# Dynamic time warping spread over 128 partitions, with a walk back of one operation per row

## The diff under test

Each batch element now lies on eight partitions with ten rows each (8 x 10 rows for 77, three of them padding). The 16 DMAs that place the distances are issued by two engines instead of one. VectorE makes all rows of costs in eight passes of ten rows, all partitions at once; between passes a matmul with a shift matrix hands the last row of a part to the next partition. A pass repeats on all partitions; the part whose turn it is gets its valid rows. The directions are worked out for all rows in one go, and one long scan gives, for every cell, the column at which the path leaves the row. The walk back is then one operation with a summed output per row, in eight passes with a matmul between them. The table of exits goes back to row layout by 16 DMAs, issued ahead of the walk in the program. The path is made from two comparisons per batch element. The distance matmuls take the squares of four elements at once, and the constants grow by 536 columns (five new tables).

```diff
+PARTS = P // B
+ROWS = -(-CTX // PARTS)
...
+    out["place"] = np.tile(np.arange(2 * T, dtype=np.float32), (P, 1))
+    out["next_part"] = ((t[None, :] == t[:, None] + 1) & (t[None, :] % PARTS != 0)).astype(np.float32)
+    out["last_part"] = ((t[None, :] == t[:, None] - 1) & (t[:, None] % PARTS != 0)).astype(np.float32)
+    out["part"] = (t[:, None] % PARTS == np.arange(PARTS)[None, :]).astype(np.float32)
+    out["batch_of_part"] = (t[:, None] // PARTS == np.arange(B)[None, :]).astype(np.float32)
...
+                act.wait_ge(S["rest_cleared"], 1)
+                for b in range(B // 2 + 1, B, 2):
+                    act.dma_start(d[parts(b)], dist[:, b]).then_inc(S["act_moved"], 16)
+                act.wait_ge(S["exits_ready"], 2)
+                for b in range(1, B, 2):
+                    act.dma_start(by_row[:, b], exits[parts(b)]).then_inc(S["act_by_row"], 16)
...
+                for b in [b for b in range(B) if b < B // 2 or b % 2 == 0]:
+                    sp.wait_ge(S["rooted"], b // GROUP + 1)
+                    sp.dma_start(d[parts(b)], dist[:, b]).then_inc(S["sp_moved"], 16)
...
+                for b in range(0, B, 2):
+                    sp.dma_start(by_row[:, b], exits[parts(b)]).then_inc(S["sp_by_row"], 16)
...
+                    pe.matmul(p_d[0:CTX, g % 2], half[:], sq[:, g % 2], start=True, stop=False)
+                    for j in range(GROUP):
+                        last = pe.matmul(p_d[0:CTX, g % 2, j], K["ctxT"][:, GROUP * g + j], XT[:, GROUP * g + j], start=False, stop=j == GROUP - 1)
+                    last.then_inc(S["dist_ready"], 1)
+                for k in range(1, PARTS):
+                    pe.wait_ge(S["row_ready"], (ROWS + 1) * k - 1)
+                    pe.matmul(p_s[:, 0:J], K["next_part"], R[:, ROWS, 1:J + 1], start=True, stop=True).then_inc(S["edge_turned"], 1)
+                for k in range(1, PARTS):
+                    pe.wait_ge(S["stepped"], (ROWS + 1) * k - 1)
+                    pe.matmul(p_s[:, 0:1], K["last_part"], state[:, 0:1], start=True, stop=True).then_inc(S["state_turned"], 1)
...
+                for k in range(PARTS):
+                    if k:
+                        dve.wait_ge(S["edge_turned"], k)
+                        dve.tensor_tensor(R[:, 0, 1:J + 1], p_s[:, 0:J], edge[:], ALU.add).then_inc(S["row_ready"], 1)
+                    for n in range(ROWS):
+                        wait(dve, S["row_ready"], (ROWS + 1) * k + n)
+                        dve.tensor_tensor(above[:, n % 2], R[:, n, 0:J], R[:, n, 1:J + 1], ALU.min).then_inc(S["best_ready"], 1)
+                        dve.wait_ge(S["best_ready"], ROWS * k + n + 1)
+                        dve.tensor_tensor_scan(R[:, n + 1, 1:J + 1], above[:, n % 2], d[:, n], BIG, ALU.min,
+                                               ALU.add).then_inc(S["row_ready"], 1)
...
+                dve.tensor_tensor(left[:], before[:, :, 0:J], before[:, :, 1:J + 1], ALU.min).then_inc(S["seen_left"], 1)
+                dve.tensor_tensor(gone[:], before[:, :, 0:J], before[:, :, 1:J + 1], ALU.is_le).then_inc(S["seen_diagonal"], 1)
...
+                dve.tensor_tensor(left[:], this[:, :, 0:J], left[:], ALU.is_lt).then_inc(S["seen_left"], 1)
...
+                dve.scalar_tensor_tensor(gone[:], gone[:], -1.0, two_j, ALU.mult, ALU.add).then_inc(S["gone_ready"], 1)
...
+                dve.scalar_tensor_tensor(gone[:], left[:], 0.0, gone[:], ALU.is_equal, ALU.mult).then_inc(S["gone_masked"], 1)
...
+                dve.tensor_tensor_scan(exits[:].rearrange(flat), left[:].rearrange(flat), gone[:].rearrange(flat), 0.0,
+                                       ALU.mult, ALU.add).then_inc(S["exits_ready"], 1)
...
+                for k in range(PARTS):
+                    if k:
+                        dve.wait_ge(S["state_turned"], k)
+                        dve.tensor_tensor(state[:, ROWS:ROWS + 1], p_s[:, 0:1], end[:, 0:1], ALU.add).then_inc(S["stepped"], 1)
+                    for n in reversed(range(ROWS)):
+                        wait(dve, S["stepped"], (ROWS + 1) * k + ROWS - 1 - n)
+                        dve.scalar_tensor_tensor(hit[:, n % 2].rearrange("p (j a) -> p j a", a=2), place, state[:, n + 1:n + 2],
+                                                 bcast(exits[:, n], 2, 2), ALU.is_equal, ALU.mult,
+                                                 accum_out=state[:, n:n + 1]).then_inc(S["stepped"], 1)
...
+                for b in range(B + 1):
+                    if b < B:
+                        dve.tensor_scalar(path[:, b], by_row[:, b], turned[:, 0, b:b + 1], None, ALU.is_equal).then_inc(S["same"], 1)
+                    if b:
+                        dve.wait_ge(S["same"], b)
+                        dve.scalar_tensor_tensor(path[:, b - 1], place[0:IP, :, 0], turned[:, 1, b - 1:b], path[:, b - 1],
+                                                 ALU.is_le, ALU.mult).then_inc(S["on_path"], 1)
+                for g in range(GROUPS):
+                    dve.wait_ge(S["expanded"], GROUP * g + GROUP)
+                    dve.tensor_tensor(X[:, group(g)], X[:, group(g)], p_x[:, g], ALU.add)
```

More of the change, by code:

```diff
@@ L2598, in l3_xattn @@
     I, J = CTX, T
-    UNROLL = 4
-    TRIPS = (I - 1) // UNROLL
-    assert TRIPS * UNROLL == I - 1
+    IP = PARTS * ROWS
+    LAST = I - ROWS * (PARTS - 1)
     with Stage(nc) as s:
[L2603 to L2721, removed]
-                            f.turn(n)
-                            for j in range(UNROLL):
-                                f.count(above(R1[:, n, j], 1 - j % 2))
-                                f.count(goes_left(R1[:, n, j], d0[:, n, j], j % 2))
-                                f.count(compare(R0[:, n, j], j % 2))
-                                f.until(2)
-                                f.count(cost(R2[:, n, j], d1[:, n, j], 1 - j % 2))
-                                f.until(1)
-                                f.count(goes_diagonal(w0[:, n, j], d0[:, n, j], j % 2))
-                                f.count(goes_up(w0[:, n, j], d0[:, n, j], j % 2))
-                                f.until(2)
-                        c.link(goes_left(R[:, I], wl[:, I - 1], (I - 1) % 2))
-                        c.link(compare(R[:, I - 1], 0))
-                        c.link(goes_diagonal(W[:, I - 1], wl[:, I - 1], 0))
-                        c.link(goes_up(W[:, I - 1], wl[:, I - 1], 0))
-                        dve.memset(taken[:], 0.0)
-                        c.link(dve.memset(inflow[:], 0.0))
-                        c.link(dve.memset(inflow[:, J - 1:J], 1.0))
-                        def row_back(j):
-                            return dve.tensor_tensor_scan(on_row[:, j, ::-1], left_row[:, j, J:0:-1], inflow[:, ::-1], 0.0,
-                                                          ALU.mult, ALU.add)
-                        dve.engine_nop().then_inc(chosen, 1)
-                        dve.wait_ge(left_copied, 1)
-                        row_back(0).then_inc(row_ready, 1)
-                        k = Chain(dve, back, 2)
-                        with dve.Fori(0, TRIPS) as n:
-                            for j in range(UNROLL):
-                                m = n * UNROLL + j
-                                k.turn(m)
-                                dve.wait_ge(row_stored, 1 + m)
-                                dve.wait_ge(left_copied, m + 2)
-                                wait(dve, row_ready, 1 + m + 1, alone=passed)
-                                k.link(dve.tensor_tensor(taken[:, :, 0:J], bcast(on_row[:, j % 2], 1, 2),
-                                                         w_trips[:, TRIPS - 1 - n, UNROLL - 1 - j], ALU.mult))
-                                k.link(dve.tensor_tensor(inflow[:], taken[:, 0, 1:J + 1], taken[:, 1, 0:J], ALU.add))
-                                row_back(1 - j % 2).then_inc(row_ready, 1)
-                    @block.scalar
-                    def _(act):
-                        act.wait_ge(chosen, 1)
-                        act.sem_inc(row_ready, 1)
-                        act.sem_inc(row_stored, 1)
-                        act.copy(left_row[:, 0], lf[:, I - 1]).then_inc(left_copied, 1)
-                        with act.Fori(0, TRIPS) as n:
-                            for j in range(UNROLL):
-                                act.wait_ge(row_ready, 1 + n * UNROLL + j)
-                                act.copy(left_row[:, 1 - j % 2], l_trips[:, TRIPS - 1 - n, UNROLL - 1 - j]).then_inc(left_copied, 1)
-                    @block.gpsimd
-                    def _(pool):
-                        pool.wait_ge(row_ready, 1 + 1)
-                        pool.tensor_copy(on[:, I - 1], on_row[:, 0]).then_inc(row_stored, 1)
-                        with pool.Fori(0, TRIPS) as n:
-                            for j in range(UNROLL):
-                                wait(pool, row_ready, 1 + n * UNROLL + (j + 2), alone=passed)
```

(164 more changed lines are left out.)

## The computation

```python
def _L3_xattn_ref(teacher_features, student_features):     # (16, 77, 128), (16, 128, 128)
    def _pairwise_euclidean(a, b):
        aa = jnp.sum(a * a, axis=-1)[:, None]
        bb = jnp.sum(b * b, axis=-1)[None, :]
        return jnp.sqrt(jnp.maximum(aa + bb - 2.0 * (a @ b.T), 0.0))
    def _dtw_cost(D):
        row0 = jnp.cumsum(D[0])
        def row_step(prev_row, d_row):
            first = d_row[0] + prev_row[0]
            def col_step(left, inp):
                d_ij, up, diag = inp
                r = d_ij + jnp.minimum(jnp.minimum(up, left), diag)
                return (r, r)
            ...
    def _backtrack(R, T1, T2):
        # from (T1 - 1, T2 - 1): argmin of [diagonal, up, left], T1 + T2 - 1 steps
        ...
    def _align_one(small, large):
        D = _pairwise_euclidean(small, large)
        R = _dtw_cost(D)
        i_idx, j_idx, valid = _backtrack(R, T_small, T_large)
        contrib = small[i_idx] * valid[:, None]
        return jnp.zeros((T_large, d)).at[j_idx].add(contrib)
    return jax.vmap(_align_one)(teacher_features, student_features)
...
x = x + _L3_xattn_ref(ctx_1024, _layernorm(x, axis=-1))
x = x + _L3_ffn_ref(_layernorm(x, axis=-1), ...)
```

## Where the time went without the edit

| | before |
|---|---|
| median of 3 runs | 3050.1 us (3047.4 to 3053.62) |
| the profiled execution | 3050.91 us, span 3049.1 us |
| busy PE / PEld | 1957.6 us (64%) / 1430.8 us (47%) |
| busy DVE | 1835.4 us (60%), 2945 instructions |
| busy ACT / POOL | 958.1 us (31%) / 942.8 us (31%) |
| mean granted TensorE clock | 0.755 |

### Profiler output for the unedited kernel

How to read it: one execution, slowest core, us unless ns; L and a number is a source line. 1 busy time by engine, 2 the same in 40 slices (tenths; PEclk the granted TensorE clock), 3 DMA queues, 4 the chain that set the end, 5 groups by cost and what they waited for, 6 DMA issues and landing times. The chain is left out here.

```text
span 3049.1 us, 35178 instructions
## 1 busy us (share of the span) xinstructions
PE 1957.6 (64%) x12113; PEld 1430.8 (47%) x12113; DVE 1835.4 (60%) x2945; ACT 958.1 (31%) x1502; POOL 942.8 (31%) x719
## 2 busy tenths in 40 slices
PE   5947879778689674899993436654843342000898
PEld 3533468544568532789981124333531031000787
DVE  4753554345364599565555368994259954974554
ACT  3533332234233340211102247773242121011332
POOL 2204323332133282110102246772107830022233
PEclk9958989899779887798886655555875566555799
DMA  1000000000000000000000000001000002001000
GB/s 57 2 2 1 1 16 22 10 1 1 5 22 22 6 0 0 1 1 1 0 1 0 0 6 1 1 1 56 1 3 0 0 7 9 0 0 8 17 27 25
DMA packets 42403, 25.46 MB, mean 8 GB/s; under 512 B 13384, under 2 KB 40587, under 8 KB 42123
## 3 DMA queue, kind: packets, MB, share of 16 engines
q1 hardware_dynamic: 41008, 22.81, 3.3%
q10 hardware_dynamic: 1243, 0.63, 0.1%
HBM read 21.12 MB, written 1.05 MB: 7 GB/s over the span
## 5 line engine op out<-in xcount | busy, mean ns | idle before, releaser
L1929 POOL TENSOR_TENSOR x_residual<-x_residual,gated 128x512 f32<-128x512 f32 x112 | 147.2, 1314 | 346.6 <-DVE gated L1867 315.0
L1789 PEld LDWEIGHTS p_out<-w_out,hidden 128*128 128x128 f32 x1792 | 216.5, 191 | 11.7 <-issue 4.0
L1789 PE MATMUL p_out<-w_out,hidden 128*128 128x128 f32 x1792 | 217.2, 275 | 0.0
L964 DVE TENSOR_REDUCE row_max<-p_scores 128x8 f32<-128x1024 f32 x96 | 113.0, 1219 | 158.1 <-PE p_scores L890 158.1
L1453 DVE TENSOR_REDUCE excess_and_count<-excess_and_sign 128x32 f32<-128x2496 f32 x64 | 175.8, 2747 | 35.8 <-ACT excess_and_sign L1501 35.2
L2798 PE MATMUL p_expanded<-context,path 77*128 77x128 f32 x32 | 7.2, 425 | 273.1 <-PEq L185 273.1
L1325 POOL TENSOR_TENSOR over_threshold<-over_threshold,threshold_step 128x1232 f32<-128x1232 f32 x64 | 143.8, 2247 | 95.5 <-DVE threshold_step L1457 95.5
L1010 ACT ACTIVATE probs_transposed<-p_scoresT 128x512 f32<-128x512 f32 x192 | 110.3, 602 | 197.2 <-PE p_scoresT L898 197.2
L1891 DVE SCALAR_TENSOR_TENSOR hidden<-p_mul,b_mul,activated 128x512 f32<-128x512 f32 x144 | 106.4, 749 | 94.4 <-ACT activated L1847 69.2
L301 PE MATMUL ln_transposed<-constants,x_normed 128*128 128x128 f32 x224 | 50.9, 421 | 161.1 <-DVE x_normed L281 161.1
L1847 ACT ACTIVATE activated<-p_in,b_in 128x512 f32<-128x512 f32 x144 | 97.3, 687 | 178.9 <-PE p_in L205 170.5
(11 more groups left out here) (559 smaller groups left out, 5472.0 us busy)
## 6 DMA issues: line engine op xcount, KB each, us to landing
constants<-in_constants SPq DMA_DIRECT2D x1, 2247.0 KB
w_in_and_mul<-in_L_ffn_w SPq DMA_DIRECT2D x16, 128.0 KB, 2.2
w_in_and_mul<-in_L_ffn_W SPq DMA_DIRECT2D x16, 128.0 KB, 2.2
w_in<-in_L_ffn_w SPq DMA_DIRECT2D x8, 256.0 KB, 5.8
w_out<-in_L_ffn_w SPq DMA_DIRECT2D x8, 256.0 KB, 6.2
w_in_and_mul<-in_L_ffn_rw SPq DMA_DIRECT2D x16, 128.0 KB, 2.1
w_out<-in_L_ffn_w SPq DMA_DIRECT2D x8, 128.0 KB, 2.3
w_out<-in_L_ffn_Wo SPq DMA_DIRECT2D x8, 128.0 KB, 2.2
```

The lines of the kernel that those rows point to most:

```text
L964: dve.tensor_reduce(top[:, n % 2, 8 * half:8 * half + 8], p_s[:, 2 * half:2 * half + 2].rearrange("p r h k -> p (r h) k"), AX.X, ALU.max). ...
L1789: last = pe.matmul(py[:, u % 2, t], hid[:, u % 2, c, t * P:(t + 1) * P], wo[:, e % 2, c], start=c == 0, stop=c == NC - 1)
L1929: pool.tensor_tensor(part, part, gated[:, u % 2], ALU.add).then_inc(S["added"], 1)
```

## Expected

The stage was taken as one serial chain with TensorE idle, so savings there leave the total. Terms: -8 - 38 + 10 - 67 - 19 = -122 us, with 2 us for constants -120, so 2930 us, range 2908 to 2954.

## Measured

Faster: a run takes 4.4% less time than it did.

| | before | after |
|---|---|---|
| median | 3049.73 us (3047.4 to 3053.62, 4 runs) | 2916.52 us (2910.43 to 2919.72, 4 runs) |
| ratio | | 0.956, 95% interval [0.954, 0.958] |
| the profiled execution | 3050.91 us, span 3049.1 us | 2910.43 us, span 2908.6 us |
| busy DVE | 1835.4 us | 1763.9 us |
| granted clock | 0.755 | 0.771 |

What follows compares the result with a forecast made beforehand.

Steps and rivals of the forecast that it cites:

- one serial chain: Whole stage: one serial chain with TensorE idle, so a microsecond saved there should leave the total.
- The term for the forward pass: Forward loop: only a dependent minimum and scan per row, plus seven hand-overs; 108 us becomes 70, minus 38.
- the directions for the whole table: After the forward rows: five passes over 1280 columns take 7 us and the scan about 3, plus 10.
- The term for the walk: Walk back: one operation with summed output per row, 40 us, plus hand-overs, 8; 115 us becomes 48, minus 67.
- the placement of the distances: Before the first minimum: two issuing engines and an earlier last group bring data 8 us sooner, between 0 and 14.
- The end of the stage: After the walk: path DMAs (25 us) leave; comparisons 8, states 2, expansion and adds from 8 to 4; minus 19.
- The constants: Kernel start: the larger constants table costs about 2 us.
- The case for a slower kernel: Forward and backward steps: each takes 0.53 us longer through late semaphore or sum, giving back 127 us, 3057 us; slower 0.02.

## Review

### Why the prediction was right

The forecast was 2930 us with a range of 2908 to 2954; the kernel takes 2916.5 us against 3049.7, a gain of 133 us where 120 were reckoned.

**The main cause.** The stage is one serial chain on VectorE, and the change makes the chain shorter: 295.9 us become 162.1, and the stage after it still takes 219.5 us, so all of it reaches the end. The largest part is the walk back, 113.3 us to 48.1, half of the gain. It is shorter because a row is now one operation and the read of its sum (0.53 us) where it was three dependent operations, and not mainly because two helper engines left the chain. With the three operations kept and the copies of ScalarE and GpSimd removed, the old walk took 92.3 us and the kernel 3030.9. So 21 us of the walk's gain is the waits on the helpers and the turns of the loop, which was unrolled in that kernel, and 44 us the single operation.

**The term for the forward pass was right.** It was said that a row keeps only a dependent minimum and scan, that 80 rows and seven hand-overs make 70 us, and that the directions for the whole table add 10. They took 71.1 and 10.4. Two small errors cancelled: a row is 0.785 us instead of 0.75, since both operations cost 0.02 us more on 128 partitions, and a hand-over adds 1.2 us instead of 1.5. Why this pays: a row of the old loop took 1.38 us (77 minima start between 2572.5 and 2677.3), of which the dependent minimum and scan account for 0.75, so each of the four extra operations added about 0.16, the loop's own pauses included. When two comparisons went back into the new loop, a row grew from 0.785 to 1.06 us, 0.14 for each, and the kernel to 2936.1 us.

**The term for the walk was right.** 80 rows of 0.50 us and seven hand-overs of 1.1 us, 48 us in all, were forecast; 0.53 and 0.87 were measured, 48.1 us together. The summed output is a second instruction of 0.08 us in the trace. The Trainium skill ("VectorE: DVE Perf Modes", the section on two Vector instructions with no wait between them) says that an operation which writes out its accumulator is two instructions; this trace agrees, with 80 reads beside the 80 operations.

**The step that was mis-sized is the placement of the distances.** It was put at 8 us less, between 0 and 14, on the ground of two issuing engines and an earlier last group. It came to 18.7, outside its own bounds, and this is most of why the gain was 133 us and not 120. It has three parts.

- The first DMA is issued 3.5 us earlier, 8.1 us after the layernorm instead of 11.6. TensorE starts on the distances 1.5 us after the layernorm instead of 4.1, since it no longer waits for a scaling on GpSimd.
- From the first issue to the last packet the copies take 10.9 us instead of 22.1, and the forecast had no term for their new destination. With the changed kernel issuing all 16 from one queue they took 12.6 us; with the kernel before issuing from two queues, 17.6. So 7 to 9.5 of these 11.2 us come from the shape of the copy: each DMA now writes ten rows to each of eight partitions, where it wrote 77 rows into one. In the kernel before, the packets went on for 8.9 us after the last issue; in the changed kernel it is about 2.
- From the last packet to the first minimum it is 1.3 us instead of 5.2: a barrier between two blocks and four memsets stood there and are gone. The forecast counted them as time of the copies. This part, 3.9 us, is read from the two traces; no run takes it out alone.

It is not that more DMA engines share a copy. The Trainium skill ("DMA: Bandwidth & Descriptors", on why a DMA increments its semaphore by 16) says that a copy uses the largest number of engines up to 16 that divides the slowest dimension of both sides, dimensions of size 1 left out; that gives 11 for the old copy and 8 for the new one. The packets agree: 1408 are 16 times 77 + 11 before and 16 times 80 + 8 after, and the packets under 512 bytes are 176 and 128, or 16 times 11 and 8. By engines alone the new copy would be the slower one. With four destination partitions per DMA there were 1344 packets, 16 times 80 + 4, and the copies still took only 12.0 us. Why the old form is slow stays open: it writes into a single partition, more engines meet there, and its rows lie 516 bytes apart where those of the new tile lie 512 apart. Between the old form and the new the three change together in every run.

**The end of the stage gained 22.9 us instead of 19.** The path DMAs left the chain as forecast. The new end was reckoned at 14 us (2 for the states, 8 for 32 comparisons, 4 for the expansion and the adds) and took 12.2: 1.4 for the states, 7.4 for the comparisons, and 3.4 for the adds and the barrier, since the expansion's matmuls ran beside the comparisons. The old end was 35 us rather than the 33 reckoned.

**The constants** cost 0.8 us at the start (landed at 15.8 instead of 15.0 us), where 2 were reckoned. The case for a slower kernel, 0.53 us more for each of the 240 dependent steps, did not arise: the dependent gaps stayed at 0.03 to 0.04 us. So the forecast was short by 13 us: 10.7 in the placement, 3.9 in the end and 1.2 in the constants, less 1.9 in the walk and 0.9 in the forward pass.

**The 128 partitions are not what made the row steps fast.** The minimum took 0.273 us on 16 partitions and 0.29 on 128, the scan 0.405 and 0.42. With four partitions of twenty rows per batch element the kernel took 2918.5 us in its one run, and its stage 163.9 us instead of 162.1: 9.4 us more for the whole-table operations, 8 less for hand-overs. The spread over partitions pays only where whole tables are worked on. How much it pays beside the old 16 partitions was not run. By an estimate from these two kernels (9.4 us more for 1280 more columns), the whole-table operations over 77 rows of 128 columns on 16 partitions would take some 73 us instead of 10.4, and 14 us of hand-overs and 4 us of padding rows would go, so that about 45 of the 134 us hang on the spread.

### What to carry to other kernels

In a serial chain on one engine, count the dependent operations per step and price each by its duration and about 0.04 us. Independent ones between them cost less than their duration of 0.28 us, here about 0.14 to 0.16 each: starts lie 0.20 apart, and part of that is time in which the dependent one waits anyway. Work that needs no order is best taken out of the loop and done on a table spread over partitions, as long as the extra hand-overs cost less than the width saves. Price a small copy by its shape too: here the new destination was worth 7 to 9.5 us and the second queue 2 to 4.5. And before calling a stretch of the trace the time of its copies, look for the last packet: 5.2 of 27.3 us here were a barrier, memsets and waiting behind it.

### What the runs showed of the hardware that was not expected

- Sixteen copies of 77 rows of 512 bytes, each into one partition, took 22.1 us from the first issue to the last packet; sixteen copies of 80 such rows, each into eight partitions, took 12.6 us from the same single queue, and 12.0 us into four partitions from two queues. A second queue saved 4.5 us in the first form and 1.7 in the second.
- A VectorE minimum of 128 columns took 0.273 us on 16 partitions and 0.29 on 128, a scan 0.405 and 0.42.
- A float32 operation of 1280 columns took 1.49 us and the scan 2.82; at 2560 columns they took 2.83 and 5.49. From 1280 to 2560 columns that is 1.05 ns a column, and 2.09 for the scan, twice as much.
